# Gated attention and NF4 feed-forward block: padded rows in memory, another softmax, a cleared buffer in parts, a new order of loads

### What is the reference?

```python
# per core: x (128, 512), ctx (128, 512), float32
x = x + tanh(g_xattn) * attention(layernorm(x), ctx)
x = x + tanh(g_ffn) * ffn(layernorm(x))

# attention: 32 query heads in 8 groups of 4; group g shares key and value head g
Q = (q @ Wq.T).reshape(b, s, 8, 4, 128)
K = (k @ Wk.T).reshape(b, s, 8, 128)
V = (v @ Wv.T).reshape(b, s, 8, 128)
scores = einsum('bqhed,bkhd->bheqk', Q, K) * 128 ** -0.5
scores = where(causal, scores, finfo.min)
out = einsum('bheqk,bkhd->bqhed', softmax(scores), V).reshape(b, s, 4096) @ Wd.T

# ffn: M = 1792; the weights are NF4 codes (int32) with one absmax for 64 of them
W = (NF4_CODE[q].reshape(-1, 64) * absmax[:, None]).reshape(shape)
h = silu(x @ Wgate.T) * (x @ Wup.T)
ffn = h @ Wdown.T
```

### Which lines change?

- Every row of the weights and of the codes in memory gets 64 elements (256 bytes) of zeros behind it; the halves of a piece lie one behind the other in memory.
- The first piece comes in four loads of one block of columns each, and the first projection waits for them one by one.
- The causal mask is float32 and is added by VectorE to the scores; TensorE's mask product, in bfloat16, is gone. The greatest score of a row is taken from the masked scores and becomes, scaled, the bias of the exponentials. There are four exponentials in a group, one for each head, and they give the row sums as they go; VectorE's reduction for the sums is gone.
- absmax is cleared in two parts, after the biases of the dequantisation, and its first part is loaded after ctx, x and the first three half pieces.
- LOADS, ACT_COUNTS, DVE_COUNTS are others, and the first and later spreads of absmax stand at other places among VectorE's steps.

```diff
 for part in range(len(SCALE_PARTS)):
-    DVE_STEPS.insert(DVE_STEPS.index((CHUNK_PART.index(part), "hold")) if part else 0, (part, "spread"))
+    DVE_STEPS.insert(DVE_STEPS.index((CHUNK_PART.index(part), "scale")), (part, "spread"))
-ACT_COUNTS = (11, 0, 0, 4, 0, 4, 0, 3, 0, 0, 1, 1, 2, 0, 0, 1, 4, 1, 0, 4, 2, 0, 0, 1,
-    4, 1, 0, 3, 2, 0, 0, 3, 1, 1, 1, 0, 0, 4, 0, 2, 0, 9, 3, 2, 1, 1, 6, 0)
-DVE_COUNTS = (2, 3, 3, 10, 1, 1, 3, 0, 3, 3, 5, 0, 4, 3, 3, 2, 3, 3, 1, 4, 0, 0, 1, 0,
-    0, 8, 0, 5, 7, 1)
+ACT_COUNTS = (8, 0, 0, 5, 3, 3, 0, 3, 0, 1, 1, 0, 0, 0, 0, 2, 4, 0, 0, 3, 3, 0, 0, 3,
+    3, 0, 0, 3, 3, 0, 0, 3, 2, 0, 0, 2, 0, 5, 1, 3, 1, 3, 5, 3, 3, 0, 4, 0)
+DVE_COUNTS = (5, 1, 1, 10, 1, 2, 2, 0, 4, 0, 7, 0, 5, 1, 2, 4, 5, 1, 2, 1, 0, 0, 0, 4,
+    0, 6, 2, 4, 8, 3)
-LOADS = "ccsxtpppcppcpsppppcpgpcppcpppppcppcpppcpppcppcpppcppcppsppppccccccc"
+LOADS = "ctcpppxspcgpppcpppcppcppcppspppccppppppccppppppcpppccppcpcpcppccscc"
...
             def load_half_piece(n, half):
+                if n == 0:
+                    for e in (2 * half, 2 * half + 1):
+                        cols = slice((e - 2 * half) * D, (e - 2 * half + 1) * D)
+                        sp.dma_start(piece[0][:, e, :], weights[0][half][:, cols]).then_inc(block_in[e], 16)
+                    return
...
-                sp.dma_start(flat(piece[n % RING][:, HALVES[half], :]), weights[n][:, half * PIECE // 2:(half + 1) * PIECE // 2]
+                sp.dma_start(flat(piece[n % RING][:, HALVES[half], :]), weights[n][half][:, 0:PIECE // 2]
                              ).then_inc(piece_in[n % RING][half], 16)
             def load_chunk(c):
-                sp.dma_start(codes_of(c), ff_q[c]).then_inc(q_in[c], 16)
+                sp.dma_start(codes_of(c), ff_q[c][:, 0:CHUNK]).then_inc(q_in[c], 16)
...
-                    sp.wait_ge(absmax_zero, 1)
+                    sp.wait_ge(absmax_zero, 1 + part)
...
             def exps(g):
-                act.wait_ge(shifted, g + 1)
-                scores = flat(prob[g % 2][:, :, :])
-                nc.scalar.activation(scores, scores, ACT.Exp, scale=SCALE).then_inc(exp_done, 1)
+                i = g % 2
+                act.wait_ge(bias_done, g + 1)
+                for e in range(NE):
+                    ins = nc.scalar.activation(prob[i][:, e, :], prob[i][:, e, :], ACT.Exp, bias=bias[i][:, e:e + 1],
+                                               scale=SCALE, accum_out=rsum[i][:, e:e + 1])
+                ins.then_inc(exp_done, 1)
...
             def softmax(g):
                 i = g % 2
                 dve.wait_ge(s_done, g + 1)
-                nc.vector.tensor_reduce(most[i][:, :], s_ps[:, :].rearrange("p (e k) -> p e k", e=NE), AX_X, ALU.max).then_inc(max_done, 1)
+                if g == 0:
+                    dve.wait_ge(mask_done, 1)
                 if g >= 2:
                     dve.wait_ge(p_turned, g - 1)
+                nc.vector.tensor_tensor(prob[i][:, :, :], s_ps[:, :].rearrange("p (e k) -> p e k", e=NE),
+                                        mask[:, :].unsqueeze(1).to_broadcast([P, NE, S]), ALU.add).then_inc(masked, 1)
+                dve.wait_ge(masked, g + 1)
+                nc.vector.tensor_reduce(bias[i][:, :], prob[i][:, :, :], AX_X, ALU.max).then_inc(max_done, 1)
                 dve.wait_ge(max_done, g + 1)
-                nc.vector.tensor_tensor(prob[i][:, :, :], s_ps[:, :].rearrange("p (e k) -> p e k", e=NE),
-                                        most[i][:, :].unsqueeze(2).to_broadcast([P, NE, S]), ALU.subtract).then_inc(shifted, 1)
+                nc.vector.tensor_scalar(bias[i][:, :], bias[i][:, :], -SCALE, None, ALU.mult).then_inc(bias_done, 1)
             def inverse_sum(g):
-                i = g % 2
                 dve.wait_ge(exp_done, g + 1)
-                nc.vector.tensor_reduce(rsum[i][:, :], prob[i][:, :, :], AX_X, ALU.add).then_inc(sums_done, 1)
-                dve.wait_ge(sums_done, g + 1)
-                nc.vector.reciprocal(rinv[i][:, :], rsum[i][:, :]).then_inc(rinv_done, 1)
+                nc.vector.reciprocal(rinv[g % 2][:, :], rsum[g % 2][:, :]).then_inc(rinv_done, 1)
...
-            nc.vector.memset(absmax[:, :], 0.0).then_inc(absmax_zero, 1)
             for i, part in enumerate(ACT_PARTS):
                 nc.vector.memset(act_bias[:, i:i + 1], PARTS[part][1]).then_inc(bias_set, 1)
+            for first, last in ((0, SCALE_PARTS[0][1]), (SCALE_PARTS[0][1], SCALES)):
+                nc.vector.memset(absmax[:, first:last], 0.0).then_inc(absmax_zero, 1)
...
                     for e in range(NE):
-                        if e % 2 == 0:
+                        if i == 0:
+                            pe.wait_ge(block_in[e], 16)
+                        elif e % 2 == 0:
                             piece_wait(i, e // 2)
...
             def scores(g):
                 if g:
-                    pe.wait_ge(shifted, g)
-                nc.tensor.matmul(s_ps[:, :].rearrange("p (e k) -> p e k", e=NE), ident_16[:, :],
-                                 mask[:, :].unsqueeze(1).to_broadcast([P, NE, S]), start=True, stop=False)
+                    pe.wait_ge(masked, g)
                 pe.wait_ge(proj_copied, PROJECTIONS.index(("q", g)) + 1)
                 for e in range(NE):
-                    mm = nc.tensor.matmul(s_ps[:, e * P:(e + 1) * P], q_t[g % 2][:, e, :], k_t[:, g, :], start=False, stop=(e == NE - 1))
+                    mm = nc.tensor.matmul(s_ps[:, e * P:(e + 1) * P], q_t[g % 2][:, e, :], k_t[:, g, :], start=True, stop=True)
                 mm.then_inc(s_done, 1)
...
+    def padded(a):
+        return np.concatenate([a, np.zeros_like(a[..., :PAD])], axis=-1)
...
-    return {"weights": np.stack([pieces[name][i] for name, i in PIECES]),
-            "ff_q": np.concatenate(codes, axis=1).reshape(P, CHUNKS, CHUNK).transpose(1, 0, 2),
+    return {"weights": padded(np.stack([pieces[name][i] for name, i in PIECES]).reshape(-1, P, 2, PIECE // 2).transpose(0, 2, 1, 3)),
+            "ff_q": padded(np.concatenate(codes, axis=1).reshape(P, CHUNKS, CHUNK).transpose(1, 0, 2)),
```

More of the change, by code:

```diff
@@ L27 @@
 PIECE = KT * D
+PAD = 64
 PROJECTIONS = [("k", 0), ("v", 0), ("q", 0), ("q", 1), ("v", 1), ("q", 2), ("k", 1)] + [("q", g) for g in range(3, NG)]
@@ L138, in build @@
         ident = sb("ident", [P, P])
-        ident_16, mask = sb("ident_16", [P, P], BF16), sb("mask", [P, P], BF16)
+        mask = sb("mask", [P, P])
         gate_raw, gate = sb("gate_raw", [P, 2]), sb("gate", [P, 2])
@@ L151, in build @@
         o_t = [sb(f"o_t{i}", [P, NE, S]) for i in range(2)]
-        most, rsum, rinv = ([sb(f"{n}{i}", [P, NE]) for i in range(2)] for n in ("most", "rsum", "rinv"))
+        bias, rsum, rinv = ([sb(f"{n}{i}", [P, NE]) for i in range(2)] for n in ("bias", "rsum", "rinv"))
         attention = ExitStack()
@@ L164, in build @@
         x_in, ctx_in, gates_in, out_done = sem("x_in"), sem("ctx_in"), sem("gates_in"), [sem(f"out_done{half}") for half in range(2)]
+        block_in = [sem(f"block_in{e}") for e in range(NE)]
         piece_in = [[sem(f"piece_in{i}_{half}") for half in range(2)] for i in range(RING)]
         q_in, absmax_in = [sem(f"q_in{c}") for c in range(CHUNKS)], [sem(f"absmax_in{i}") for i in range(len(SCALE_PARTS))]
-        ident_zero, ident_done, ident_16_done = sem("ident_zero"), sem("ident_done"), sem("ident_16_done")
+        ident_zero, ident_done = sem("ident_zero"), sem("ident_done")
         absmax_zero, spread = sem("absmax_zero"), sem("spread")
@@ L175, in build @@
         piece_used, proj_copied = sem("piece_used"), sem("proj_copied")
-        s_done, max_done, shifted = sem("s_done"), sem("max_done"), sem("shifted")
-        exp_done, sums_done, rinv_done, norm_done = (sem(n) for n in ("exp_done", "sums_done", "rinv_done", "norm_done"))
+        s_done, masked, max_done, bias_done = sem("s_done"), sem("masked"), sem("max_done"), sem("bias_done")
+        exp_done, rinv_done, norm_done = (sem(n) for n in ("exp_done", "rinv_done", "norm_done"))
         p_turned, p_t_done, o_done, o_t_done, x1_done = (sem(n) for n in ("p_turned", "p_t_done", "o_done", "o_t_done", "x1_done"))
@@ L262, in _ @@
                                     pattern=[[-1, P]], channel_multiplier=1).then_inc(mask_done, 1)
-            pool.wait_ge(ident_done, 1)
-            nc.gpsimd.tensor_copy(ident_16[:, :], ident[:, :]).then_inc(ident_16_done, 1)
             pool.wait_ge(half_set, 1)
@@ L532, in piece_wait @@
             def piece_wait(n, half):
-                pe.wait_ge(piece_in[n % RING][half], 16 * (n // RING + 1))
+                pe.wait_ge(piece_in[n % RING][half], 16 * (n // RING + (n % RING != 0)))
             def project(what):
@@ L622, in _ @@
             pe.wait_ge(ident_done, 1)
-            pe.wait_ge(ident_16_done, 1)
-            pe.wait_ge(mask_done, 1)
             for _ in range(WARM_UP):
```

### Where does the old version spend its time?

How to read it: one execution, slowest core, us unless ns; L and a number is a source line. 1 busy time by engine, 2 the same in 40 slices (tenths; PEclk the granted TensorE clock), 3 DMA queues, 4 the chain that set the end, 5 groups by cost and what they waited for, 6 DMA issues and landing times.

```text
span 160.9 us, 1937 instructions; the slowest of 8 cores (155.5 to 160.9 us)
## 1 busy us (share of the span) xinstructions
PE 139.5 (87%) x666; PEld 97.0 (60%) x666; DVE 127.0 (79%) x155; ACT 116.0 (72%) x135; POOL 2.5 (2%) x12
## 2 busy tenths in 40 slices
PE   4601998969589999999999999999959999999991
PEld 4501966855489895876949587645724445485450
DVE  6298367594933999896999979989979699998962
ACT  3569087645834786999779896893939999999700
POOL 3010000000000000000000000000010000000000
PEclk9975599999956999999999999999999999999999
DMA  5699999999997999989999999999900000000001
GB/s 168 160 167 244 354 313 276 217 315 284 285 354 255 323 203 320 284 257 260 355 275 315 312 340 259 265 332 286 341 29 4 2 0 0 0 2 0 0 0 65
DMA packets 9561, 33.07 MB, mean 205 GB/s; under 512 B 1208, under 2 KB 1464, under 8 KB 9536
## 3 DMA queue, kind: packets, MB, share of 16 engines
q1 hardware_dynamic: 9552, 32.95, 68.7%
HBM read 32.69 MB, written 0.26 MB: 205 GB/s over the span
## 4 chain that ended last, share of the span: by engine, by line
PE 74%; DMA 16%; DVE 3%; SPq 2%; issue 1%; DVEq 0%; ACT 0%
PE bank L552 19%; DMA piece<-weights 16%; PE bank L611 15%; PE bank L587 15%; PE bank L672 7%; PE bank L564 4%; PE bank L579 4%; PE bank L572 2%; PE bank L600 2%; PE bank L545 2%; DVE absmax L468 2%; PE bank L560 1%; SPq L240 1%; PE bank L619 1%; SPq L225 1%
## 5 line engine op out<-in xcount | busy, mean ns | idle before, releaser
L552 PE MATMUL bank<-xn_t,piece 128*128 128x128 f32 x256 | 32.1, 286 | 3.8 <-DMA piece<-weights 3.1
L552 PEld LDWEIGHTS bank<-xn_t,piece 128*128 128x128 f32 x256 | 31.0, 201 | 4.4 <-DMA piece<-weights 2.9
L410 DVE SCALAR_TENSOR_TENSOR line<-line,held 128x1024 f32<-128x1024 f32 x21 | 25.6, 1221 | 6.8 <-ACT held L291 6.8
L291 ACT ACTIVATE bent<-ff_w,act_bias 128x1024 f32<-128x1024 int32 x21 | 24.0, 1143 | 9.5 <-DMA ff_w<-ff_q 9.4
L414 DVE SCALAR_TENSOR_TENSOR line<-line,bent 128x1024 f32<-128x1024 f32 x21 | 25.6, 1218 | 1.6 <-ACT bent L291 0.9
L587 PE MATMUL bank<-piece,o_t 128*128 128x512 f32 x56 | 26.3, 592 | 0.0
L291 ACT ACTIVATE held<-held,act_bias 128x1024 f32<-128x1024 f32 x21 | 24.0, 1141 | 3.2 <-DVE held L406 3.2
L423 DVE SCALAR_TENSOR_TENSOR ff_w<-line,absmax 128x1024 f32<-128x1024 f32 x21 | 25.6, 1218 | 0.1
L611 PE MATMUL bank<-ff_w,xn_t 128*128 128x512 f32 (+1 forms) x64 | 24.6, 540 | 0.3 <-ACT xn_t L295 0.3
L291 ACT ACTIVATE bent<-bent,act_bias 128x1024 f32<-128x1024 f32 x21 | 23.9, 1140 | 0.0
L291 ACT ACTIVATE line<-ff_w,act_bias 128x1024 f32<-128x1024 int32 x21 | 23.9, 1139 | 0.0
(11 more groups left out here) (59 smaller groups left out, 122.4 us busy)
## 6 DMA issues: line engine op xcount, KB each, us to landing
piece<-weights SPq DMA_DIRECT2D x40, 512.0 KB, 11.4
ff_w<-ff_q SPq DMA_DIRECT2D x21, 512.0 KB, 12.8
xs<-x SPq DMA_DIRECT2D x1, 256.0 KB, 2.9
ctx<-ctx_t SPq DMA_DIRECT2D x1, 256.0 KB, 3.2
out<-xs SPq DMA_DIRECT2D x2, 128.0 KB, 2.0
absmax<-ff_scales SPq DMA_DIRECT2D x2, 40.0 KB
absmax<-ff_scales SPq DMA_DIRECT2D x2, 32.0 KB
absmax<-ff_scales SPq DMA_DIRECT2D x2, 16.0 KB
```

The costliest lines, as they stand in the source:

```text
L291: nc.scalar.activation(dst[:, :], src, ACT.Prelu, bias=act_bias[:, i:i + 1], scale=slope, alpha=alpha).then_inc(done, 1)
L410: nc.vector.scalar_tensor_tensor(total, total, CEILING, held[c % 2][:, :], ALU.min, ALU.add).then_inc(summed, 1)
L552: mm = nc.tensor.matmul(bank[:, e * P:(e + 1) * P], w[:, e, k * P:(k + 1) * P], tokens[:, k, :], start=(k == 0), stop=(k == KT - 1))
```

### How long did it take before?

| what | before |
|---|---|
| time, median of 3 runs | 162.29 us (162.11 to 163.03) |
| the profiled execution: its own time | 162.74 us |
| its span (slowest core, core 5) | 160.9 us; the cores 155.5 to 160.9 |
| TensorE busy | 139.5 us, 87% |
| VectorE busy | 127.0 us, 79% |
| ScalarE busy | 116.0 us, 72% |
| loads | 32.69 MB read, mean 205 GB/s over the span |
| chain that ended last | PE 74%, DMA 16%, DVE 3% |

### What was predicted before the run?

Loads were taken to bound the kernel before 45 us, TensorE almost without a break from then to 157.2 us. Sum: 162.3 - 2 - 1.9 - 1 - 0.5 = 156.9, say 157 us, range 152.5 to 161.5.

### Faster or slower?

Run time went down by 6.4%.

| what | before | after |
|---|---|---|
| time, median | 162.2 us | 152.0 us (151.93 to 152.24) |
| ratio | | 0.9363, 95% interval 0.9332 to 0.9395: 10.3 us less |
| span of the profiled execution, slowest core | 160.9 us | 150.2 us |
| TensorE / VectorE / ScalarE busy | 139.5 / 127.0 / 116.0 us | 137.8 / 123.6 / 122.5 us |
| read from memory, mean rate | 32.69 MB, 205 GB/s | 32.69 MB, 219 GB/s |

In some executions part of the cores show a lower granted clock, down to about 0.8, and the time is up to 24 us longer: such executions are left out of every time and ratio in this text, and such cores out of every rate. The two last rows of the table are medians over the cores of one profiled execution.

A forecast was written before the change was run, and what follows sets the result against it.

The forecast's parts named there:

- the strided pieces: Weight-piece loads: padding may lift their rate, counted 0.5 us, though ten per cent of rate up to 45 us would be about 3.
- The earlier start: Start of the kernel: ctx and first piece issued about 4 us earlier, no longer behind clearing absmax; 2 us gained.
- The eight mask products: Mask products leave TensorE, all on the chain: 0.43 + 7 x 0.22 = about 1.9 us gained.
- The softmax on the other engines: Softmax on VectorE and ScalarE: neither wins nor loses on the path; ScalarE's four short exponentials 0.5 us more per group.
- The clock: TensorE's low-clock slices, 8 to 20 and 44 to 52 us: less idle time leaves less at low clock, 1 us gained.

### Why the prediction missed

The time fell from 162.2 to 152.0 us, ratio 0.9363 (0.9332 to 0.9395); forecast were 157 us and a range from 152.5 to 161.5. The direction held, the size was half of what came.

**The main cause, and the step that failed.** The loads were faster in every stretch, because the two halves of a weight piece, each fetched by its own load, now lie one behind the other in memory as blocks of 512 KB. Before, a half was 128 rows of 4 KB with 8 KB from one to the next. With this alone put into the kernel before, without any padding, it took 156.8 us, 5.4 us less, and its rate from 20 to 100 us rose from 299.5 to 321.5 GB/s (medians of the cores) at the same full share of the DMA engines. TensorE's waits for pieces fell from 12.3 to 8.25 us. The prediction named the strided pieces, but counted 0.5 us for all of the new layout and spoke of the padding only: "The padding may lift the rate of the strided pieces". It took the rate of the loads before as given, and only weighed that ten per cent more of it up to 45 us would be about 3 us. From 20 to 40 us the rate rose by 14% (283 to 322.5 GB/s), and 5.4 us came of it. In the trace of before the DMA engines were nearly always busy while slices stood as low as 203 GB/s; that left room for a faster layout, but didn't show it, as the slices of a kernel with a higher mean rate also swing, between 273 and 361 GB/s.

**The padding.** It was the first explanation after the result, and it fell. With the padding taken out of the kernel after, it took 151.2 us (one execution), and with padding behind the codes alone 151.3 to 152.0. Where the halves were left in one row, padding gave 2.4 us (ratio 0.9852, 0.9768 to 0.9935); where they lay one behind the other as well, 155.8 instead of 156.8 us, which the intervals do not separate. So padding mends a part of what the 8 KB distance does, and nothing that these runs separate once the halves have no gaps. Why that distance slows the transfers isn't shown by any run. The Trainium skill, page "DMA: Bandwidth & Descriptors", section "Latency and other measured facts", states that copies lose rate when the distance from row to row in memory is a large power of two: 207 GB/s at 512 KiB, 164 at 2 MiB and 103 at 4 MiB, and 214 again with 4 KiB of padding, but not with 192 bytes. It advises to pad by a few KiB or to lay tiles out contiguously. The direction and the contiguous cure agree with the 299.5 and 321.5 GB/s here, at a distance of 8 KiB; 256 bytes of padding helped here in part (318.5 GB/s median).

**How far the rate could go.** In the kernel after the loads run at 324 to 326 GB/s from 20 to 100 us, and in its variants at up to 332. The Trainium skill, page "HBM Reference", section "Specifications (TRN2)", gives about 358 GB/s for a core when both cores of a pair load. The rates measured here lie below it and agree with it as a bound.

**The earlier start: forecast 2 us, measured about 1.5.** The forecast took the gain from the bytes that are loaded earlier. With the old start put back into the kernel after, it took 152.5 to 154.2 us. In 20 us the new start had loaded 0.65 MB more, worth 2.0 us at 325 GB/s, and its first projection began 1.85 us earlier (10.6 instead of 12.45 us, medians). The size held within its error. That the bytes and not the begin of the projection set it is not shown, as both would give nearly the same.

**The eight mask products: forecast 1.9 us, measured 0.0 in the time.** (Their durations before, 0.43 and seven times 0.22 us, add up to 1.97.) With the softmax of before in the kernel after, it took 152.0 us again; the feed-forward products began 0.55 us later (107.9 against 107.35 us). The step that failed is that work taken from TensorE shortens the time by its full length. In part it became waiting: TensorE's waits for pieces after 20 us are 1.35 us in the kernel after and 0.6 with the mask products, but the loads of the profiled executions also differed (324.5 and 330.5 GB/s). Beside a kernel without mask products whose loads ran at 329 GB/s and whose feed-forward products began at 106.4 us, they cost 1.5 us up to that stage, near the forecast. From there on the clock, told below, decides which core is the slowest, and hides them: that kernel took 151.3 to 152.0 us. So the products did cost TensorE time, and how much of it reaches the time of the slowest core stays open between 0 and 1.5 us.

**The softmax on the other engines: forecast neutral.** The four exponentials of a group take 1.64 us instead of 0.62, twice the 0.5 us more that were forecast, and ScalarE's busy time rose from 116.0 to 122.5 us. On the slowest core of either kernel TensorE's longest wait for ScalarE is 0.7 us, so the step that nothing changes on the path held.

**The clock: forecast 1 us, more gained early and part given back late.** On the slowest core of before, TensorE waited 2.74 us for the second half of a piece, until 45.0 us, and from 45 to 51 us its granted clock was 0.50, the level of 1.2 GHz. Its products took twice as long there: eight score products 1.71 us, and 0.89 in the next group.

```profile
45.02 3.78 PE bank L552 x16
48.80 0.43 PE bank L560
49.23 1.71 PE bank L564 x8
50.93 0.63 PE bank L572 x4
...
56.21 0.89 PE bank L564 x8
```

By these rows the stretch cost about 3.2 us on this core, an estimate from what the same products take at the full clock (1.79, 0.22, 0.89 and 0.44 us). In the kernel after, and in the kernel before with the halves one behind the other, all cores have a clock of 1.00 from 40 to 60 us in the profiled execution; before, four of eight had 0.83 to 0.91. The faster loads thus took the low clock away with the waits.

Behind the second normalisation (TensorE waits 1.7 us there in both kernels) it went the other way: in the profiled executions the clock fell on seven of the eight cores, against two of eight before. Core 6 of the kernel after, granted clock third from last in each row:

```profile
105.00:110.00 5.00, 3.03 (x9) 1.53 (x9) 4.15 (x9) 2.73 (x4) 0.56 (x1) 0.84 0.12 51
110.00:115.00 5.00, 5.00 (x10) 2.03 (x10) 4.85 (x6) 4.32 (x5) 0.00 (x0) 0.81 0.01 3
115.00:120.00 5.00, 5.00 (x13) 2.28 (x12) 4.97 (x6) 4.11 (x5) 0.00 (x0) 1.00 0.01 2
```

The means of 0.84 and 0.81 hold some 3.5 us at 0.50 between 108 and 112 us, again 1.2 GHz. Core 7, the one that kept its clock:

```profile
105.00:110.00 5.00, 3.03 (x11) 1.45 (x10) 3.84 (x8) 3.51 (x5) 0.55 (x1) 1.00 0.11 43
110.00:115.00 5.00, 5.00 (x13) 2.13 (x13) 4.85 (x6) 4.24 (x5) 0.00 (x0) 1.00 0.01 3
```

The first 32 feed-forward products take 15.67 us on core 6 and took 13.97 us on the slowest core of before: 1.7 us given back. So the slowest core, which had begun this stage at 119.7 us before and begins it at 107.7 now, 12.0 us earlier, has a span that is only 10.7 us shorter: of the 1.7 us that it lost to the clock, it gained 0.4 at the very end.

**What adds up.** By the begin of the feed-forward products (medians of the cores, one execution of each kernel):

| kernel | begin, us | step |
|---|---|---|
| before | 117.1 | |
| halves one behind the other | 111.25 | 5.85 |
| and padding | 110.25 | 1.0 |
| and all but the early start | 108.95 | 1.3 |
| after | 107.35 | 1.6 |

Of the first step, 4.05 us are shorter waits for pieces; the low clock behind them, which also went, makes up a part of the rest. The 1.3 us hold the new softmax (0.55 or 1.5 us by the two comparisons above), the order of the later loads, the step places and the four loads of the first piece. The order, the places and the four loads weren't run apart, so what each of them gives is open.

### What carries over to other kernels?

Where the DMA share is full, look at the bytes beside it: the engines here were as busy at 283 GB/s as at 322.5. So a layout in which each load reads one block without gaps is to be tried before anything is done about order. Removed work of an engine is a gain only where nothing else ends at the same time: look at its waits once the rest of the change is in. And when two executions are compared, compare the rate of their loads and the clock of their slowest cores first: 6 GB/s and one low stretch of clock hid 1.5 us here.

### What was not expected of the hardware?

- Rows of 4 KB at a distance of 8 KB, 128 in a load, ran at 283 GB/s (20 to 40 us, median of the cores), at a distance of 8,448 bytes at 311.5, and as one block at 322.5, with the DMA engines busy for 0.96 to 1.01 of the time in the three. (The stream also holds the chunks of codes, which have no gaps in any of them but for the padding.) The number of packets (9,552) did not change.
- Cores differed by up to 24 GB/s in the kernel before (290 to 314 from 20 to 100 us) and by 2 in the kernel after.
- The same pause of TensorE, 1.7 us, was followed by a lower clock on 2 of 8 cores in the profiled execution of the kernel before, on 7 of 8 in that of the kernel after, on 4 of 8 with the halves alone one behind the other, and on 1 of 8 with the whole new layout in the kernel before. It varies between executions of one kernel too: in the other three of the kernel after, two or three cores have a mean clock of 0.997 or more, so it did not fall there. What decides it was not found.
